# A recommendation tower on one core: tables picked as an upper half and two lower bytes

## What was changed

The upper half of a table is picked as before, but into a bank of its own, and ScalarE copies it as bfloat16 into the upper 16 bits of `vecs`. The lower 16 bits are two bytes: ScalarE reads each as an unsigned byte out of the table and writes it as a bfloat16 whole number, the second byte times 256. Both are picked into another bank, so that it holds a whole number below 65,536, and VectorE copies that as an unsigned 16-bit number into the lower 16 bits of `vecs`. VectorE makes no remainders any more. The second bank is `acc`. Remainders were made in halves of a table; conversions are whole tables, apart from the first. The order of work on all three engines is another, one placement of turned rows goes from VectorE to ScalarE, and spare products are 11 where they were 15.

```diff
-        rest = sb("rest", [P, 2, words])
+        rest = sb("rest", [P, 2, words], BF16)
-        sent_ids, picked = acc[0], top
+        sent_ids, picked, picked_low = acc[0], top, acc
...
+        def table_bytes(m, words, b):
+            return table[m][:, words].bitcast(U8).rearrange("p (n b) -> p n b", b=4)[:, :, b]
+        def vec_halves(h):
+            return vecs.bitcast(BF16).rearrange("d t p (n h) -> d t p n h", h=2)[:, :, :, :, h]
+        def vec_lows():
+            return vecs.bitcast(U16).rearrange("d t p (n h) -> d t p n h", h=2)[:, :, :, :, 0]
...
         def _(dve):
-            def take_rest(m, i):
-                if i == 0 and m >= 2:
-                    dve.wait_ge(rows_picked, m - 1)
-                dve.tensor_tensor(rest[:, m % 2, half_words(i)], table[m][:, half_words(i)],
-                                  upper_half(table[m][:, half_words(i)]), ALU.subtract).then_inc(rest_made, 1)
-            def take_low(m, i):
-                dve.wait_ge(rest_made, 2 * m + i + 1)
-                dve.tensor_tensor(low[:, m % 2, half_words(i)], rest[:, m % 2, half_words(i)],
-                                  upper_half(rest[:, m % 2, half_words(i)]), ALU.subtract).then_inc(low_made, 1)
+            def place_low(m):
+                dve.wait_ge(high_placed, m + 1)
+                dve.wait_ge(rows_picked, m + 1)
+                dve.tensor_copy(vec_lows()[:, :, :, 1 + len(GATHERED) + m].rearrange("d t p -> d (t p)"), picked_low[m % 2][:, :]
+                     ).then_inc(low_placed, 1)
...
         def _(act):
-            def place_picked(m):
-                act.wait_ge(rows_picked, m + 1)
-                copy(vecs[:, :, :, 1 + len(GATHERED) + m].rearrange("d t p -> d (t p)"), picked[m % 2][:, :]
-                     ).then_inc(picked_placed, 1)
+            def place_high(m):
+                act.wait_ge(high_picked, m + 1)
+                copy(vec_halves(1)[:, :, :, 1 + len(GATHERED) + m].rearrange("d t p -> d (t p)"), picked[m % 2][:, :]
+                     ).then_inc(high_placed, 1)
+            def take_rest(m, i):
+                if i == 0 and m >= 2:
+                    act.wait_ge(rows_picked, m - 1)
+                words = part_words(m, i)
+                act.activation(rest[:, m % 2, words], table_bytes(m, words, 1), ACT.Copy, scale=256.0).then_inc(rest_made, 1)
+            def take_low(m, i):
+                if i == 0 and m >= 2:
+                    act.wait_ge(rows_picked, m - 1)
+                words = part_words(m, i)
+                act.activation(low[:, m % 2, words], table_bytes(m, words, 0), ACT.Copy).then_inc(low_made, 1)
...
         def _(pe):
             def pick_low(m, i):
-                pe.wait_ge(low_made, 2 * m + i + 1)
-                    last = pe.matmul(picked[m % 2][:, :], low[:, m % 2, c * P:(c + 1) * P], chunk_rows(m, c),
+                pe.wait_ge(low_made, parts_made(m, i))
+                    last = pe.matmul(picked_low[m % 2][:, :], low[:, m % 2, c * P:(c + 1) * P], chunk_rows(m, c),
                                      start=False, stop=(c == CHUNKS - 1))
```

More of the change, by code:

```diff
@@ L10 @@
 I16 = mybir.dt.int16
+U16 = mybir.dt.uint16
+U8 = mybir.dt.uint8
 ALU = mybir.AluOpType
@@ L24 @@
 CHUNKS = 8
+JOBS = len(FOUND)
 PIECES = 4
@@ L192, in dlrm @@
         rows_picked = sem("rows_picked")
-        picked_placed = sem("picked_placed")
+        high_picked = sem("high_picked")
+        high_placed = sem("high_placed")
+        low_placed = sem("low_placed")
         transposed = sem("transposed")
@@ L210, in dlrm, with part_words, parts_made @@
         block = ctx.enter_context(nc.Block())
-        def half_words(i):
-            return slice(i * words // 2, (i + 1) * words // 2)
+        def part_words(m, i):
+            return slice(i * words // 2, (i + 1) * words // 2) if m == 0 else slice(0, words)
+        def parts_made(m, i):
+            return i + 1 if m == 0 else m + 2
         def wait_table(eng, m, c):
@@ L355, in compare @@
                                   ALU.is_equal).then_inc(onehot_made, 1)
-            def take_rest(m, i):
-                if i == 0 and m >= 2:
-                    dve.wait_ge(rows_picked, m - 1)
-                wait_table(dve, m, i * CHUNKS // 2)
-                wait_table(dve, m, (i + 1) * CHUNKS // 2 - 1)
-                dve.tensor_tensor(rest[:, m % 2, half_words(i)], table[m][:, half_words(i)],
-                                  upper_half(table[m][:, half_words(i)]), ALU.subtract).then_inc(rest_made, 1)
-            def take_low(m, i):
-                dve.wait_ge(rest_made, 2 * m + i + 1)
-                dve.tensor_tensor(low[:, m % 2, half_words(i)], rest[:, m % 2, half_words(i)],
-                                  upper_half(rest[:, m % 2, half_words(i)]), ALU.subtract).then_inc(low_made, 1)
+            def place_low(m):
[3 more added lines that the diff above has]
+                     ).then_inc(low_placed, 1)
             def sum_weights(j):
@@ L424, in _ @@
             compare(0, 7)
[L425 to L428, removed]
             compare(1, 0)
@@ L435, in _ @@
             compare(1, 6)
-            take_rest(1, 0)
             compare(1, 7)
[L438 to L441, removed]
             compare(2, 0)
+            place_low(0)
             compare(2, 1)
@@ L450, in _ @@
             compare(3, 0)
-            take_rest(2, 1)
             compare(3, 1)
-            take_low(2, 0)
-            take_rest(3, 0)
             compare(3, 2)
-            take_rest(3, 1)
-            take_low(2, 1)
             compare(3, 3)
             compare(3, 4)
+            place_low(1)
             compare(3, 5)
@@ L462, in _ @@
             compare(3, 7)
-            take_low(3, 0)
-            take_low(3, 1)
             compare(4, 0)
+            place_low(2)
             compare(4, 1)
@@ L468, in _ @@
             compare(4, 3)
-            take_rest(4, 0)
             compare(4, 4)
             compare(4, 5)
+            find_last()
+            sum_weights(0)
             compare(4, 6)
+            sum_weights(1)
+            sum_weights(2)
             compare(4, 7)
-            take_rest(4, 1)
             compare(5, 0)
-            take_low(4, 0)
-            take_low(4, 1)
-            place(dve, dve.tensor_copy, 0, 3)
             compare(5, 1)
-            take_rest(5, 0)
-            take_rest(5, 1)
-            take_low(5, 0)
             compare(5, 2)
-            take_low(5, 1)
             compare(5, 3)
+            place_low(3)
             compare(5, 4)
@@ L489, in _ @@
             compare(5, 7)
+            sum_weights(3)
             compare(6, 0)
+            place_low(4)
             compare(6, 1)
+            place(dve, dve.tensor_copy, 0, 4)
             compare(6, 2)
@@ L496, in _ @@
             compare(6, 6)
-            take_rest(6, 0)
-            take_low(6, 0)
             compare(6, 7)
[L500 to L503, removed]
             compare(7, 0)
+            place_low(5)
             compare(7, 1)
@@ L508, in _ @@
             compare(7, 4)
-            take_rest(7, 0)
             compare(7, 5)
-            take_rest(7, 1)
-            take_low(7, 0)
-            take_low(7, 1)
             compare(7, 6)
             compare(7, 7)
-            sum_weights(1)
-            sum_weights(2)
-            sum_weights(3)
+            place_low(6)
+            place_low(7)
             lay_over(0, 0, 0)
@@ L522, in _ @@
             lay_over(0, 0, 3)
+            lay_over(0, 1, 0)
             place(dve, dve.tensor_copy, 2, 0)
-            lay_over(0, 1, 0)
             lay_over(0, 1, 1)
             lay_over(0, 1, 2)
+            lay_over(0, 1, 3)
             lay_over(1, 0, 0)
-            lay_over(0, 1, 3)
             lay_over(1, 0, 1)
@@ L532, in _ @@
             lay_over(1, 1, 0)
+            lay_over(1, 1, 1)
             place(dve, dve.tensor_copy, 2, 2)
-            lay_over(1, 1, 1)
             lay_over(1, 1, 2)
@@ L545, in _ @@
             lay_over(2, 1, 0)
+            first_layer(1)
             lay_over(2, 1, 1)
@@ L549, in _ @@
             lay_over(2, 1, 3)
-            first_layer(1)
             lay_over(3, 0, 0)
             lay_over(3, 0, 1)
-            place_last(dve, dve.tensor_copy, 4)
+            place_last(dve, dve.tensor_copy, 5)
             lay_over(3, 0, 2)
             lay_over(3, 0, 3)
-            place_last(dve, dve.tensor_copy, 5)
             first_layer(2)
@@ L563, in _ @@
             lay_over(3, 1, 2)
+            lay_over(3, 1, 3)
             keep(2)
-            lay_over(3, 1, 3)
             first_layer(3)
@@ L575, in _ @@
             copy(wanted[:, 0, :], sent_ids[:, :]).then_inc(first_wanted_made, 1)
-            def place_picked(m):
-                act.wait_ge(rows_picked, m + 1)
-                copy(vecs[:, :, :, 1 + len(GATHERED) + m].rearrange("d t p -> d (t p)"), picked[m % 2][:, :]
-                     ).then_inc(picked_placed, 1)
+            def place_high(m):
[6 more added lines that the diff above has]
```

(134 more changed lines are left out.)

## The computation

```python
e = jnp.stack([tbl_0[ids[:, 0]], ..., tbl_25[ids[:, 25]]], axis=1)
combined = jnp.concatenate([dense[:, None, :], e], axis=1)
interactions = jnp.einsum('bnd,bmd->bnm', combined, combined)
z = jnp.concatenate([dense, interactions[:, TRIU_I, TRIU_J]], axis=1)
h = jnp.concatenate([z, dense], axis=1)
h = jnp.maximum(h @ W_top1 + b_top1, 0.0)      # 607 x 512
h = jnp.maximum(h @ W_top2 + b_top2, 0.0)      # 512 x 256
y = h @ W_top3
```

## The kernel as it stood

| | |
|---|---|
| median of 3 runs | 114.23 us (113.75 to 115.56) |
| the profiled execution's own time | 114.91 us |
| its span | 113.1 us |
| TensorE busy | 98.5 us (87%) |
| VectorE busy | 80.1 us (71%) |
| ScalarE busy | 58.1 us (51%) |
| GpSimd busy | 72.8 us (64%) |
| granted TensorE clock | 1.00 over the span |

### One profiled run, no edit

The page is one execution under the profiler, slowest core; times in us unless marked ns, Lnnn a source line. Parts: engine busy times, 40 slices in busy tenths (PEclk is TensorE's granted clock), DMA queues, the critical chain, the costliest instruction groups (busy, mean ns, idle before and its releaser), DMA issues.

```text
span 113.1 us, 3861 instructions
## 1 busy us (share of the span) xinstructions
PE 98.5 (87%) x1574; PEld 66.5 (59%) x1574; DVE 80.1 (71%) x254; ACT 58.1 (51%) x170; POOL 72.8 (64%) x79
## 2 busy tenths in 40 slices
PE   3899699999999999999674939989996798998992
PEld 3633254545555445444552638988784697884990
DVE  1396999999799999920069998963497769785021
ACT  4200405774403707711899997834598569483211
POOL 2777777877777787777767776777777777100000
PEclk9999999999999999999999999999999999999999
DMA  1899999999951112112212322122122112100000
GB/s 53 204 332 383 383 383 398 409 382 395 255 170 45 51 52 46 46 46 62 58 48 52 74 54 52 46 71 51 52 58 64 52 46 61 38 0 6 0 0 1
DMA packets 6802, 14.08 MB, mean 124 GB/s; under 512 B 3073, under 2 KB 4097, under 8 KB 6402
## 3 DMA queue, kind: packets, MB, share of 16 engines
q1 hardware_dynamic: 4482, 9.13, 23.0%
q0 software_dynamic: 2304, 4.72, 15.4%
HBM read 13.84 MB, written 0.00 MB: 122 GB/s over the span
## 4 chain that ended last, share of the span: by engine, by line
POOL 54%; issue 17%; PE 16%; DMA 5%; DVE 4%; POOLq 1%; ACT 1%
POOL rows L279 49%; POOL last_rows L285 5%; PE acc L787 5%; PE gram L770 5%; DMA last_rows<-joined,last_at 3%; PE top L801 2%; DVE pair_dots L395 2%; PE top L808 2%; DMA ids_sb<-in_ids_dram 2%; PE turned L739 1%; PE top L815 1%; POOLq L118 1%; DVE vecs L304 1%; ACT pair_dots L572 1%; DVE y_sb L415 1%
## 5 line engine op out<-in xcount | busy, mean ns | idle before, releaser
L279 POOL DMA_INDIRECT rows<-in_tbl_dram,ids_sb x54 | 55.1, 1020 | 17.5 <-issue 16.2
L395 DVE COPY_PREDICATED pair_dots<-over,gram 27x64 f32<-27x64 int32 (+2 forms) x128 | 27.0, 211 | 12.3 <-ACT pair_dots L572 10.2
L572 ACT ACTIVATE pair_dots<-gram 27x64 f32<-27x64 f32 (+1 forms) x128 | 26.6, 208 | 8.5 <-PE gram L770 3.5
L354 DVE TENSOR_SCALAR onehot<-wanted,row 128x512 bf16<-128x512 int16 x64 | 20.8, 384 | 3.6 <-ACT wanted L572 1.7
L572 ACT ACTIVATE vecs<-turned 128x512 f32<-128x512 f32 (+3 forms) x15 | 14.9, 1022 | 11.6 <-PE turned L730 11.5
L285 POOL DMA_INDIRECT last_rows<-joined,last_at x18 | 17.0, 943 | 5.5 <-issue 5.5
L572 ACT ACTIVATE vecs<-top 128x512 f32<-128x512 f32 x8 | 9.7, 1212 | 20.8 <-PE top L717 20.8
L703 PE MATMUL top<-onehot,table 128*128 128x512 bf16 x64 | 15.7, 379 | 1.6 <-DVE onehot L354 1.4
L787 PE MATMUL acc<-pair_dots,w_pair 128*128 128x128 f32 x128 | 15.6, 278 | 0.8 <-DVE pair_dots L395 0.8
L787 PEld LDWEIGHTS acc<-pair_dots,w_pair 128*128 128x128 f32 x128 | 14.7, 192 | 1.7 <-issue 1.7
L710 PE MATMUL top<-onehot,rest 128*128 128x512 bf16 x64 | 15.3, 379 | 0.1
(11 more groups left out here) (42 smaller groups left out, 71.7 us busy)
## 6 DMA issues: line engine op xcount, KB each, us to landing
table<-chunks SPq DMA_DIRECT2D x7, 512.0 KB, 10.4
pair_dots<-dense_rows SPq DMA_DIRECT2D x1, 1024.0 KB, 15.9
w_pair<-pair_weights SPq DMA_DIRECT2D x1, 1024.0 KB, 18.4
w_again<-dense_weights SPq DMA_DIRECT2D x1, 1024.0 KB, 21.3
wanted<-ids_by_field SPq DMA_DIRECT2D x1, 896.0 KB, 7.4
rows<-in_tbl_dram,ids_sb POOLq DMA_INDIRECT x54, 3.7
table<-chunks SPq DMA_DIRECT2D x4, 128.0 KB, 2.6
w_sb<-in_W_top_dram SPq DMA_DIRECT2D x1, 512.0 KB
```

The costliest lines, as they stand in the source:

```text
L279: pool.indirect_dma_start(out=rows[:, t, n, :], out_offset=None, in_=tables[f], in_offset=bass.IndirectOffsetOnAxis(ap=ids_sb[:, t, f:f + ...
L354: dve.tensor_scalar(chunk_rows(m, c), wanted[:, m, :], row[:, c:c + 1], None, ALU.is_equal).then_inc(onehot_made, 1)
L395: last = dve.copy_predicated(dot_cells(t, h, q, g, j, w - j), rows_over.to_broadcast([N, w - j, HALF]), gram_cells(t, h, q, RUN * g + j - ...
L572: return act.activation(dst, src, ACT.Copy)
```

## A guess before measuring

TensorE and the row gathers were taken to bound the picking stage side by side. Credits of 1.8 us for gathers and 0.6 us for earlier first grams and fewer spare products gave 114.2 - 2.4 = 111.8 us, range 109.2 to 114.6.

## Measured

The edit cost 5.5% of the run time.

| | before | changed |
|---|---|---|
| median of 4 runs | 114.9 us (113.75 to 121.23) | 120.56 us (119.59 to 122.22) |
| ratio | | 1.0549, 95% interval 1.0383 to 1.0715 |
| span of the profiled execution | 113.1 us | 117.4 us |
| VectorE, ScalarE busy | 80.1, 58.1 us | 78.2, 83.3 us |

The change makes the kernel 5.5% slower, where 2% faster was forecast. The medians are of all four runs; the ratio leaves out the disturbed, longer ones, such as those of 121.23 us before and 122.22 us after.

The account below looks back on a forecast made before the run.

Parts of the forecast that it names:

- TensorE still makes 192 picks, so the first grams stay near 54.5 us: End of picking: unchanged pick count keeps the first grams where the earlier trace has them, so not all 4.2 us arrives.
- off the path: Picking stage: VectorE is not on the path, so the 21.4 us of splits taken from it buy nothing themselves.
- ScalarE's eight placements: ScalarE's queue: it gets 16 table-sized conversions and loses none of its eight placements.
- this fits, with little room: ScalarE, busy 16 us of 10 to 50 us, can take conversions of an estimated 16 to 20 us.
- the forecast 4.2 us: Gather chain: 54 gathers each lose 77 ns of delay from splits, 4.2 us, of which 1.8 us is credited.
- The byte conversions: ScalarE: 16 table-sized conversions, estimated at 16 to 20 us from its 1.21 us 512-column copies.
- The way named as the strongest to the other side: ScalarE: half-rate byte reads; 32 us conversions plus 20 us placements outrun picking, 118 us; slower by over 2%: 0.14.
- the 2.4 us of gain forecast: Whole kernel: 1.8 us credited for gathers, 0.6 us for earlier first grams and four spare products fewer.

Follow-up runs that it names:

- both edits: The changed kernel with address and weight sums late and placements as whole words (picked vectors not the reference's): 112.78 us, 0.9895 times the kernel before.

## Afterwards

### Why the prediction was wrong

**The main cause: sums moved ahead in VectorE's queue, before their loads had landed.** Beside the new way of picking, the change moved VectorE's address sum of the last gathers and its four weight sums. They stood behind the comparisons of the seventh and eighth tables, and now stand among those of the fifth, the last weight sum behind those of the sixth. In the changed kernel VectorE reaches the address sum before its load has landed, stands 2.79 us until 32.27 us, and holds back comparisons, whose one-hot matrices TensorE needs for the picks. TensorE idles 2.73 and 1.09 us and then runs at a lower granted clock (0.73 of full speed from 35 to 40 us, a mix of its two levels of 1.2 and 2.4 GHz, where it was 1.00). With these sums moved late, behind VectorE's last placement but one, and nothing else altered, the kernel took 114.91 us, 1.0078 times the kernel before instead of 1.0549. That is 4.7 of the 5.5 percentage points, or about 5.4 us; by the changed kernel's own interval (1.0383 to 1.0715) it is between 3 and 6.4 points. The address sum and one weight sum placed as early in the kernel before cost 2.7% by themselves (1.2 to 4.2%).

**The step that failed here** was "TensorE still makes 192 picks, so the first grams stay near 54.5 us"; they began at 60.26 us. The number of products had not changed, but whether TensorE is fed depends on the order of VectorE's queue. The prediction took VectorE to be off the path, and looked at the sizes of its work and not at its order. The kernel before and the diff had what was needed:

```profile
last_starts_sb<-last_starts SPq DMA_DIRECT2D x1, 9.0 KB, 19.9
40.78 0.17 DVE L380 CUSTOM_DVE_ANT_0 last_at<-last_ids_sb,last_starts_sb 128x36 uint16<-128x36 uint16 x1
```

The address sum's load, issued at 12.4 us, took 19.9 us, so it was there at 32.3 us. VectorE compared the fifth table from about 25 us on, and the sum did no harm where it stood, at 40.8 us. The Trainium skill, page "TensorE: Matmul & The Clock Gate", section "Architectural detail: the array is 16× 32×32, not 1× 128×128", says of the queues that "ACT/DVE are strict FIFO". The trace agrees: the ids that the held-up comparisons read had been on the chip since about 10 us, and they ran only after the 2.79 us.

The 9 KB load is not alone in this. The weight sums wait for a 1 MB load that landed at about 31.94 us in the changed kernel, 0.31 us before it. By these rows, moving back the address sum alone would have left VectorE standing for the weights an estimated 2.5 us (31.94 less 29.48). No run moved one without the other.

**The second cause: half-word placements take twice the time.** The prediction counted ScalarE's eight placements as unchanged at 1.21 us, and gave VectorE's eight new ones no price. Writing 16 of every 32 bits, at the same spacing of 108 bytes, took 2.48 us on ScalarE and 2.47 us on VectorE; as whole words the same placements took 1.18 and 1.17 us. VectorE so gets 19.7 us of work where it lost 21.4 us of splits. In the changed kernel TensorE waits for this after the last pick: a 2.45 us placement must end before the first gram, TensorE idles 2.33 us there instead of 0.94, and the granted clock is then 0.66. With the sums late it shows in a second place, as 0.75 us of waiting for ScalarE in the picks: the prediction's "this fits, with little room" counted placements of 1.21 us. Also with the sums late, whole-word placements brought the ratio from 1.0078 (1.0036 to 1.0119) to 0.9895 (0.9785 to 1.0005): 1.8 points, some 2.1 us. In that run the lower half overwrites the upper, which the picked vectors then lack, so the 0.9895 is a price and no kernel to be had. Of the forms measured that keep both halves, none is faster than the kernel before.

**What was right.** The gathers are quicker without the splits: 949 to 962 ns in the mean in the four runs without them, 1011 and 1020 in the two with them. In the changed kernel that is 3.1 us over 54 of them, for the forecast 4.2 us, and the last gather starts at 92.53 us instead of 95.60; five gathers still took 1.08 to 1.23 us with no split beside them. The byte conversions were estimated at 16 to 20 us and took 18.1 us. The way named as the strongest to the other side, byte reads at half rate and about 2 us each, did not come: a whole table of 1,024 bytes at a stride of four took 1155 ns in the mean for the second byte and 1081 ns for the first. The 118 us named for it lay near the measured 120.56 us, but for another reason. The Trainium skill's page "ScalarE: Activation LUTs", section "What ACT_TABLE_LOAD costs", gives 186 ns and 0.833 ns an element with immediate operands, by an estimate 1039 ns for 1,024 elements; the conversions come out 4 to 11% above it. For 512 elements it would be an estimated 612 ns for "fp32 and bf16 alike"; at a spacing of 108 bytes the runs show 1181 ns for words and 2476 ns for halves, so the measurement decides. The conversion to 16 bits alone is not what costs ScalarE: its copy of the first wanted ids, from PSUM into 16-bit numbers next to each other, takes 0.60 us for as many elements:

```profile
3.82 0.60 ACT L559 ACTIVATE wanted<-acc 128x512 int16<-128x512 f32 x1 [1.80 <-PE acc L716]
```

**The sum.** Early sums about +5.4 us, doubled placements about +2.1 us, and what is left of the idea, -1.2 us (ratio 0.9895 with both removed, whose interval just touches 1): together the 6.3 us that 5.5% of 114.2 us are. They add up by construction, as steps from one measured ratio to the next; taken in the other order, placements first, the steps are 1.6 and 5.9 us. Of the 2.4 us of gain forecast about half was there: 1.2 us by the ratio, 1.5 us by the medians. The spans of the two profiled executions, 110.8 and 113.1 us, show 2.3 us, but the median span of the thirteen later runs of the kernel before was 112.4 us, and that of the four with both edits 111.0 us.

What was not separated is the stand at the loads from the weight sums between the comparisons, since they were moved together. By the trace the 1.09 us of TensorE's idle stand behind two weight sums, and 0.61 us of the 2.73 behind the first. Nor was it tried whether the doubling of half-word writes depends on the wide spacing; writes of 16-bit words next to each other do not show it.

### What to carry to other kernels

When a diff reorders an engine's queue, look up the load that each moved instruction waits for, all of them and not only the last to land. Take from the kernel before when it lands, and work out when the engine will now arrive there. If the engine arrives first, what stands behind it in its queue waits too, and TensorE paid twice for that here, in 3.82 us of idle and in a granted clock of 0.73. And measure what a strided write of part of a word costs before trading one whole-word placement for two of half words.

### What the runs showed of the hardware that was not expected

- A 128x512 copy from PSUM into SBUF at a spacing of 108 bytes took 1.17 to 1.21 us with float32 words and 2.47 to 2.49 us with 16-bit halves, in the mean of eight, on ScalarE and VectorE alike. A 128x512 copy from PSUM into 16-bit numbers next to each other took 0.60 us on ScalarE.
- TensorE idled 2.33 us before the first gram with the sums late, and the granted clock was 0.66 in the five microseconds that hold this gram, a mix of its two levels of 1.2 and 2.4 GHz. With whole-word placements too it idled 1.05 us at the same place, and the clock was 1.00. The four spare products behind the gram took 1.80 and 1.04 us.
- A 9 KB load issued behind 1 MB loads on the same queue needed 19.9 to 22.2 us to land, in five traces.
